# The dt and dt*x rows of a channel in one transfer of 512 KB, in place of two of 256 KB

**Trace summary.** One profiled execution on the slowest core, in us unless ns is written; L12 is line 12 of the kernel. 1 busy time (PEld: TensorE's weight loads), 2 busy tenths in 40 slices (PEclk: granted clock), 3 DMA queues, 4 the chain that ended last, 5 costly groups with the idle time before them and its releaser, 6 DMA issues. The chain is left out here.

```text
span 754.1 us, 9582 instructions
## 1 busy us (share of the span) xinstructions
PE 537.7 (71%) x2320; PEld 265.8 (35%) x2320; DVE 643.6 (85%) x1002; ACT 461.4 (61%) x906; POOL 399.6 (53%) x356
## 2 busy tenths in 40 slices
PE   3624742498787778788859877777777884797597
PEld 1101100234352334335433444243432443254454
DVE  3118898999999999999799999999999998998211
ACT  3524833487659775777549765976678664375154
POOL 1014576546674667456564667456745676466100
PEclk9999555689989998799988998999879997699589
DMA  5089899879995999598967998699959998791000
GB/s 147 28 219 239 215 270 287 198 190 239 254 245 152 289 250 246 159 252 255 242 167 197 255 272 239 161 256 260 254 149 250 254 266 214 209 237 31 0 1 15
DMA packets 93674, 151.99 MB, mean 202 GB/s; under 512 B 9886, under 2 KB 23478, under 8 KB 93622
## 3 DMA queue, kind: packets, MB, share of 16 engines
q1 hardware_dynamic: 89926, 149.62, 75.5%
q10 hardware_dynamic: 3696, 1.84, 1.2%
HBM read 140.93 MB, written 10.49 MB: 201 GB/s over the span
## 5 line engine op out<-in xcount | busy, mean ns | idle before, releaser
L395 POOL TENSOR_TENSOR prod<-state,cmat 128x512 f32<-128x512 f32 x256 | 335.6, 1312 | 235.1 <-DVE state L760 234.4
L454 ACT ACTIVATE dt_rows<-dt_rows,neg_a 128x512 f32<-128x512 f32 x256 | 179.9, 721 | 60.5 <-DMA dt_rows<-spread 55.6
L741 DVE TENSOR_TENSOR ps_dr<-dx_rows,ps_ab 128x512 f32<-128x512 f32 x256 | 173.5, 678 | 13.6 <-DMA dx_rows<-spread 7.3
L760 DVE TENSOR_TENSOR_SCAN state<-dt_rows,carry,ps_dr 128x512 f32<-128x512 f32 x128 | 162.3, 1268 | 0.0
L760 DVE TENSOR_TENSOR_SCAN state<-dt_rows,ps_dr 128x512 f32<-128x512 f32 x128 | 154.7, 1209 | 0.1
L597 PE MATMUL ps_y<-prod,cst 128*32 128x512 f32 x512 | 91.1, 722 | 72.0 <-POOL prod L395 72.0
L654 PE MATMUL ps_c<-xn2T,w 128*128 128x512 f32 x224 | 127.8, 654 | 12.6 <-ACT hid L497 12.3
L673 PE MATMUL ps_c<-w,hid 128*128 128x128 f32 x896 | 125.7, 292 | 1.4 <-ACT hid L497 1.4
L673 PEld LDWEIGHTS ps_c<-w,hid 128*128 128x128 f32 x896 | 114.9, 202 | 26.8 <-issue 23.6
L497 ACT ACTIVATE hid<-ps_c,b 128x512 f32<-128x512 f32 x112 | 77.0, 687 | 30.6 <-PE ps_c L654 30.3
L603 PE MATMUL ps_ab<-xnT,win 128*128 128x512 f32 x64 | 46.4, 815 | 17.3 <-ACT cv L472 14.6
(11 more groups left out here) (102 smaller groups left out, 593.0 us busy)
## 6 DMA issues: line engine op xcount, KB each, us to landing
dt_rows<-spread SPq DMA_DIRECT2D x256, 256.0 KB, 4.7
dx_rows<-spread SPq DMA_DIRECT2D x256, 256.0 KB, 5.1
spread<-val SPq DMA_DIRECT2D x32, 256.0 KB, 4.3
xres<-x_in SPq DMA_DIRECT2D x8, 256.0 KB, 5.1
block_out<-acc SPq DMA_DIRECT2D x8, 256.0 KB, 4.9
xt<-x_in ACTq DMA_DIRECT2D x7, 256.0 KB, 6.4
w<-w_in SPq DMA_DIRECT2D x1, 1024.0 KB
xt<-x_in SPq DMA_DIRECT2D x1, 256.0 KB, 2.9
```

The costliest lines, as they stand in the source:

```text
L395: pool.tensor_tensor(prod[:, n_mod(i), :], state[:, n_mod(i), :], cmat[:, par, :], ALU.mult).then_inc(s_pr, 1)
L454: act.activation(dt_rows[:, i % AHEAD, :], dt_rows[:, i % AHEAD, :], ACT.Exp, scale=neg_a[:, d:d + 1]).then_inc(s_de, 1)
L741: dve.tensor_tensor(ps_dr[i % DRB][:, :], dx_rows[:, i % AHEAD, :], ps_ab[par][:, :], ALU.mult).then_inc(s_dr, 1)
L760: dve.tensor_tensor_scan(state[:, n_mod(i), :], dt_rows[:, i % AHEAD, :], ps_dr[i % DRB][:, :], initial, ALU.mult, ALU.add).then_inc(s_h, 1)
```

**Old kernel.**

- median of 3 runs: 753.4 us (751.79 to 755.86)
- profiled execution: 755.93 us, its span 754.1 us
- busy in the span: PE, DVE, ACT, POOL: 71%, 85%, 61%, 53%
- DMA, the fetch queue: share of 16 engines: 75.5%, 149.62 MB in 89,926 packets
- granted TensorE clock, mean: 0.873 of full speed

**Computes.**

```python
dt = softplus(dtr @ W_dt + b_dt)
A = -exp(A_log)
dA = exp(dt_t[..., None] * A)
dBx = dt_t[..., None] * B_t[:, :, None, :] * x_t[..., None]
hstate = dA * hstate + dBx
y_t = einsum('bhdn,bhn->bhd', hstate, C_t)
...
y = (y + Dp * xc) * silu(z)
x = x + einsum('blhe,hed->blhd', y, W_out)
x = x + experts(layernorm(x))
```

**Change tried.** The scratch is laid out so that the dt row and the dt*x row of one inner channel lie side by side (2 x 512 floats, 4 KB). The two tiles `dt_rows` and `dx_rows` become one tile `rows` with both halves, filled by one transfer with one semaphore. That transfer waits for both writes to the scratch and for the scan that frees the buffer. The writes to the scratch go by the same four transfers per chunk, now to rows at a distance of 4 KB.

```diff
-        dt_rows = sb("dt_rows", [P, AHEAD, TOK])
-        dx_rows = sb("dx_rows", [P, AHEAD, TOK])
-        spread = nc.dram_tensor("spread", [2, 2, NT, P, TOK], F32, kind="Internal").ap()
+        rows = sb("rows", [P, AHEAD, 2, TOK])
+        spread = nc.dram_tensor("spread", [2, NT, P, 2, TOK], F32, kind="Internal").ap()
...
-                sp.dma_start(spread[par, w, T, :, :], val[:, w, T, :]).then_inc(s_wr[w][T], 16)
+                sp.dma_start(spread[par, T, :, w, :], val[:, w, T, :]).then_inc(s_wr[w][T], 16)
...
-                for w, rows, done in ((0, dt_rows, s_ldt), (1, dx_rows, s_ldx)):
-                    if i % DT == 0:
-                        if not isinstance(c, int):
-                            sp.compute_val(n - AHEAD + 1)
+                if i % DT == 0:
+                    if not isinstance(c, int):
+                        sp.compute_val(n - AHEAD + 1)
+                    for w in range(2):
                         sp.wait_ge(s_wr[w][T], 16 * (c + 1))
-                    nonneg(sp, s_h if w == 0 else s_dr, n - AHEAD + 1)
-                    sp.dma_start(rows[:, i % AHEAD, :], spread[par, w, T, r:r + H, :].partition_broadcast(N)
-                                 ).then_inc(done[i % AHEAD], 16)
+                nonneg(sp, s_h, n - AHEAD + 1)
+                sp.dma_start(rows[:, i % AHEAD, :, :], spread[par, T, r:r + H, :, :].partition_broadcast(N)
+                             ).then_inc(s_ld[i % AHEAD], 16)
...
-                act.wait_ge(s_ldt[i % AHEAD], fetched(c, i))
-                act.activation(dt_rows[:, i % AHEAD, :], dt_rows[:, i % AHEAD, :], ACT.Exp,
+                act.wait_ge(s_ld[i % AHEAD], fetched(c, i))
+                act.activation(rows[:, i % AHEAD, 0, :], rows[:, i % AHEAD, 0, :], ACT.Exp,
...
-                dve.wait_ge(s_ldx[i % AHEAD], fetched(c, i))
+                dve.wait_ge(s_ld[i % AHEAD], fetched(c, i))
...
-                dve.tensor_tensor(ps_dr[i % DRB][:, :], dx_rows[:, i % AHEAD, :], ps_ab[par][:, :],
+                dve.tensor_tensor(ps_dr[i % DRB][:, :], rows[:, i % AHEAD, 1, :], ps_ab[par][:, :],
...
-                dve.tensor_tensor_scan(state[:, n_mod(i), :], dt_rows[:, i % AHEAD, :], ps_dr[i % DRB][:, :],
+                dve.tensor_tensor_scan(state[:, n_mod(i), :], rows[:, i % AHEAD, 0, :], ps_dr[i % DRB][:, :],
```

More of the change, by code:

```diff
@@ L239, in build @@
         s_wr = [[sem(f"spread_{w}{T}") for T in range(NT)] for w in range(2)]
-        s_ldt = [sem(f"dt_rows_{r}") for r in range(AHEAD)]
-        s_ldx = [sem(f"dx_rows_{r}") for r in range(AHEAD)]
+        s_ld = [sem(f"rows_{r}") for r in range(AHEAD)]
         s_de = sem("decay_ready")
@@ L333, in load @@
             def load(dst, c, done):
-                rows = x[bass.ds(c * TOK, TOK), :].rearrange("(t p) c -> p t c", p=P)
-                sp.dma_start(dst[:, :, :], rows).then_inc(done, 16)
+                rows_in = x[bass.ds(c * TOK, TOK), :].rearrange("(t p) c -> p t c", p=P)
+                sp.dma_start(dst[:, :, :], rows_in).then_inc(done, 16)
             def spread_out(c, w, T, par):
@@ L370, in step @@
                         sp.wait_ge(s_ad, 1 + E * (cd + 1))
-                        rows = out[bass.ds(cd * TOK, TOK), :].rearrange("(t p) c -> p t c", p=P)
-                        sp.dma_start(rows, acc[:, :, :]).then_inc(s_out, 16)
+                        rows_out = out[bass.ds(cd * TOK, TOK), :].rearrange("(t p) c -> p t c", p=P)
+                        sp.dma_start(rows_out, acc[:, :, :]).then_inc(s_out, 16)
                     if i == SP_AT["residual"]:
@@ L532, in step @@
                     act.wait_ge(s_xn, TT * ca)
-                    rows = x[bass.ds(ca * TOK, TOK), :].rearrange("(t p) c -> p t c", p=P)
-                    act.dma_start(xt[:, :, :], rows).then_inc(s_x, 16)
+                    rows_in = x[bass.ds(ca * TOK, TOK), :].rearrange("(t p) c -> p t c", p=P)
+                    act.dma_start(xt[:, :, :], rows_in).then_inc(s_x, 16)
                 for i in range(DI):
```

**Forecast.** VectorE was taken to bound steady work, the DMA engines only the first fetches; 753.4 less 3 us for their sooner end, other terms put at nothing, gave 750.5 us, range 745.5 to 755.0.

**After the run.** The edit cost 2.8% of the run time.

The changed kernel takes 774.0 us (median of 4 runs, 770.59 to 779.5) against 753.16 us (now 4 runs, 751.79 to 755.86): ratio 1.0279, 95% interval 1.0213 to 1.0346. It is slower, by 20.8 us. The execution profiled is the fastest of the four, 770.59 us with a span of 768.8 us, 14.7 us over the span of before; what follows accounts for these 14.7 us.

What follows compares the result with a forecast made beforehand.

Steps and rivals of the forecast that it cites:

- the reading of the stages: From 415 to 505 us VectorE sets the pace, busy 89.52 of 90 us; the change pays only where DMA engines bind.
- the first fill: Sixteen fetches of 256 KB from 40.86 us, 4.19 MB, put at 17.0 us at 246 GB/s, to 57.9.
- the wait for the x tile: x tile asked for at 47.45 us, caught among the first fetches; VectorE starts its statistics at 58.36, on the path.
- the gain in rate: First fetches: rows of 4 KB halve the packets, rate up 15 to 20%, kernel 2.5 to 3 us sooner.
- the strongest way to end slower: Larger fetch packets hold back the x tile, landing 3 us later, kernel 756.5 us; slower by over 0.5% given 0.11.
- tying dt to dt*x: First pair lands together at about 45 us; decay starts under 1 us later, swallowed by VectorE's wait for the x tile.
- full from the first statistics on: VectorE has no idle time from 58.36 to about 660 us, so its start there sets the end.

**Why the prediction was wrong.**

The forecast was 750.5 us, with 755.0 as the upper end and 0.11 for slower; measured were 774.0 us, 20.8 over the kernel before.

Right was the reading of the stages. In steady work VectorE sets the pace, and it did so after as well: it was busy 89.14 of 90 us although the DMA share rose from 0.88 to 0.98. Right was that the first fill (the first channels of rows, fetched from 41 to 58 us) is where the change acts most, and that the wait for the x tile there is on the path.

The step that failed is the gain in rate, put at 15 to 20%, for rows of 4 KB, which was to end the fill 2.5 to 3 us sooner. (On the 17.0 us that were put for the fill such a gain is 2.2 to 2.8 us; and 246 GB/s was the rate of the stretch behind the fill, where the fill itself moved 268. Eighteen fetches had gone out by 52.3 us, not sixteen.) I found no row for its price and put in a gain by the plain argument that half as many packets cost less. The rate in the first fill fell from 268 to 236 GB/s, by 12%. The argument does hold for another source: with 128 different rows of the expert weights per transfer, rows of 4 KB moved at 358 GB/s and rows of 2 KB at 310. Here, though, each transfer reads 8 rows for 128 partitions, and there the long rows cost 70.0 us of DMA engine time per MB in place of 63.0. The Trainium skill, "Perfetto Trace Analysis", section "DMA Optimizations", says that batching small transfers into larger ones, from 2 KB to 4 or 8 KB, can raise the throughput a lot. Taken for the pieces of 2 and 4 KB here, the runs agree in direction for different rows (310 to 358 GB/s) and not for rows that 16 partitions share (268 to 236), and the measurement decides.

The second fault is one of size. I had named the strongest way to end slower: that larger fetch packets hold back the small ones of the x tile, for 3 us, and 756.5 us in all. The range ended at 755.0, below even that. It came, and larger: the x tile took 16.1 us to land in place of 10.9. The packets show the mechanism. While both queues had work the x tile got about one packet through for one of the fetch queue, before (515 to 577) and after (508 to 506), while a fetch packet grew from 0.116 to 0.254 us of an engine's time; by estimate that alone is 4.6 of the 5.2 us. The Trainium skill, "DMA: Bandwidth & Descriptors", section "Queues, rings and completion order", states that each engine takes turns between the queues it has work for packet by packet, a packet there being a group of descriptors. The counts agree with turns that go by packets and not by bytes, and a turn here was one packet of the profile.

The third fault is that tying dt to dt*x was put at nothing: the first decay was to start under 1 us later, and the wait for the x tile was to swallow it. The first decay started 2.06 us later (46.41 against 44.35), and ScalarE asks for the x tile only behind the second decay, which was 1.70 us late. So the tie doesn't vanish in that wait but lengthens it. The runs give the tie's own price. With the new layout and everything else as before the kernel took 751.0 us and asked for the x tile at 47.27 us. With both rows waited for besides, in two transfers of 256 KB under one semaphore, it took 753.82 us and asked at 48.50. That is about 2.8 us, which the gain of the layout offset.

Last, VectorE was taken to be full from the first statistics on. It was not: before the change it already waited 2.19 us for the x tile of the third chunk, and after it 7.35 us. The slower transfers met a second such wait there, and VectorE was 12.31 us late by then.

So the main cause of the 20.8 us: one transfer of 512 KB with rows of 4 KB, out of 8 rows that 16 partitions each share, is slower per byte (236 against 268 GB/s while the engines are full) and takes longer turns beside the x tile. Splitting that transfer alone gave back all of the loss (753.82 us). About 12.4 us of it went by way of the x tile: with that tile loaded a chunk's step earlier in both kernels, they lay only 753.06 - 744.66 = 8.4 us apart. Of the 7.2 us between the profiled executions of these two, VectorE lost 5.4 between 60 and 145 us, where the full DMA engines moved 245 GB/s in place of 261. Open is why these rows are read so slowly: the sharing, the small block of addresses, or that the kernel writes the scratch itself.

**What to carry to other kernels.**

Longer rows don't make a transfer cheaper whatever the source: where one row is read for many partitions, time both lengths before you change the layout. When a queue is kept full of large packets, look for the small load on another queue that some engine waits for; here it got its turns by packets, so its landing time grew with its neighbour's packets (10.9 to 16.1 us). The cure is to ask for it before the queue fills: here that was worth 9.6 us in the kernel before (754.26 to 744.66 us), with nothing else changed. And look at what stands behind a wait that you lengthen: here it was the request for that load.

**What the runs showed of the hardware.**

- Reading 8 rows of the scratch for 128 partitions moved 268 GB/s in rows of 2 KB, where 128 different rows of the same length, of another tensor, moved 310 to 336 GB/s, all at a DMA share of 0.90 or more. With rows of 4 KB it was 236 to 239 against 358 GB/s.
- Engine time per MB fell by 7% from 2 KB to 4 KB with different rows (43.5 to 40.5 us) and rose by 11% with shared ones (63.0 to 70.0 us).
- Two queues that both had work got about one packet through for one (577 to 515, and 506 to 508 after the packets of one had doubled in bytes).
- A load of 528 packets of about 500 bytes beside the full fetch queue landed 10.9 us after its issue with neighbours of 2 KB and 16.1 us with neighbours of 4 KB.
